# Sparse graph-attention stage: pair's first layer one step earlier, tile 10 alone, division ahead of the scores, tile 0 in halves

## The chip, the cores and the metric

One core of one Trainium2 chip runs the whole program in one launch. The metric is the device time of one execution in microseconds (us); before the change it is 409.18 (median of three runs, 408.86 to 409.63). Engines are called TensorE (PE, with its weight loads as PEld), VectorE (DVE), ScalarE (ACT), GpSimd (POOL) and SyncE (SP).

## What is computed

Two graph layers over 1354 nodes with 512 features, each followed by a residual and a layer norm. The change touches only the second layer with its residual and norm, which is, cut down:

```python
def _L1_gnn_ref(x, adj, W, a1, a2, W1, b1, W2, b2, W3, b3, W4, b4):
    Wh = einsum('nf,hfd->hnd', x, W)                  # 8 heads of 64
    e_src, e_dst = einsum('hnd,hd->hn', Wh, a1), einsum('hnd,hd->hn', Wh, a2)
    e = leaky_relu(e_src[:, :, None] + e_dst[:, None, :], 0.2)
    e = where(adj[None] > 0, e, -9e15)
    h = elu(einsum('hnm,hmd->hnd', softmax(e, -1), Wh))
    out = relu(transpose(h).reshape(n, -1) @ W1.T + b1)   # 512 -> 256
    out = relu(out @ W2.T + b2)                           # 256 -> 128
    out = relu(out @ W3.T + b3)                           # 128 -> 256
    return out @ W4.T + b4                                # 256 -> 512
x = layernorm(x + _L1_gnn_ref(x, adj, ...))
```

The adjacency is sparse (a handful of neighbours in a row), which the kernel uses.

## The kernel before

`front` (lines 195 on) is the first two stages: it reads adj, builds lists of neighbours, does the first graph layer and its norm, and writes one record of 528 floats a node (512 of Wh, 8 + 8 scores) to `rec_dram`. It ends some 231 us into the span. `layer1_sparse` (line 1514) is the third stage, the one that is changed. A dense fallback stands behind a flag and is not run with these inputs.

The nodes lie in NT = 11 tiles of 128 rows, numbered 0 to 10; the last has 74 rows. The edges of a tile are packed into CT = 6 chunks of 128 slots (4 in tile 10). For a tile t the work is:

- GpSimd gathers the records of the neighbours, one indirect DMA a chunk, into one of three buffers G (line 1584). From tile 3 on it first waits for the product on TensorE that last read that buffer (`sum_full`, line 1582).
- TensorE brings the rows' own scores to the slots and sums the weights (`to_slots`, lines 1821 and 1826); VectorE copies them out (`take_here`, 1680 and 1682).
- VectorE makes the scores (`scores`, 1690 to 1694, which wait for the records), ScalarE the exponential (1636), VectorE three bf16 parts of the weights (1699 to 1702, "weight parts" below) and the long product of the records with the weights (`weigh`, 1705, 3072 elements a partition), and the 0/1 matrix of slots to rows (`make_slots`, 1673), which ScalarE casts (`flatten`, 1629).
- TensorE multiplies slots and records (`gather_up`, 1843, 12 matmul instructions, 8 in tile 10; "the product of tile t on TensorE"). VectorE divides (`divide`, 1713). ScalarE and VectorE make the ELU (1650, 1651, 1653, `join` 1719).
- TensorE turns the result by four transposes (`flip`, 1835), ScalarE copies it (1624).
- The four dense layers run for a pair of tiles at once: the first with 16 matmul instructions of 256 columns, the second with 4, the third with 4 (all of them line 1810, each followed by a bias and relu on ScalarE, 1617), the fourth with 4 a tile (1889).
- VectorE adds b4 to the residual input (1789), adds the layers' result (`residual`, 1723) and takes the statistics (1725, 1726). `variance` (1730) and `normalise` (1737 to 1742) wait on a power on GpSimd between them (1592). Tiles 0 to 7 are normalised together, 8, 9 and 10 each by itself. SyncE stores tiles 0 to 7 at once (1606), then 8, 9 and 10 (1606, 1608).

The order on each engine is written out by hand, as a loop over steps s. Each engine runs its own list in order, and semaphores join them. Step s holds, before the change: tile s's product and tile s+1's scores, tile s-1's division and ELU, tile s-2's join and flip. Pair g (tiles 2g and 2g+1; the last group, g = 4, has three tiles, 8, 9 and 10) has its first layer in the even step 2g+4 and layers two to four in the odd step 2g+5; its residuals are in step 2g+6. The loop's last step on TensorE and ScalarE is 13.

```python
                if s < NT:
                    weigh(s)
                    if s + 1 < NT:
                        make_slots(s + 1)
                    take_here(s + 1)
                    if s + 1 < NT:
                        scores(s + 1)
                if 1 <= s <= NT:
                    divide(s - 1)
```

## Time and profile before

| what | us |
|---|---|
| median of three runs | 409.18 |
| the profiled execution's own time | 407.14 |
| its span, first to last instruction | 405.3 |
| start of the third stage's block | 231 |
| weight parts of tile 6 written (L1702) | 312.46 |
| product of tile 10 on TensorE ends | 366.07 |
| store of tiles 0 to 7 issued | 382.66 |
| last store issued | 395.69 |

Over the span TensorE is busy for 321.5 us (79%), VectorE for 271.8 (67%), GpSimd for 203.4 (50%), ScalarE for 164.9 (41%). These shares are averages over three stages; what limits the third is read from its own stretches. In a row of the timeline the idle time of the engine ahead of the instruction, and what ended it, stands in square brackets; "xN" is a number of merged instructions. A start-to-start distance in the chain of waits is the time that a piece takes there, queueing included.

### The profile page before, as it was taken

Reading aid. Unit: us, or ns where it says so; the run is one execution under the profiler, and the core shown is the slowest. Engines: PE = TensorE matmul, PEld = TensorE weight load, DVE = VectorE, ACT = ScalarE, POOL = GpSimd, SP = SyncE. Lnnn points to the kernel's source line nnn. Section 1 sums busy time; section 2 is a strip of 40 time slices with the busy share of each in tenths; the row PEclk is TensorE's granted clock in tenths of the full one; section 3 lists DMA queues with packets and bytes.
Section 4 is the critical chain, followed back from the end, with each engine's and each line's share of the span. In section 5 each row is a group of like instructions: output and inputs, shape, how many; then the busy total and the mean of one; then the engine's idle time right before and its main releaser. Section 6 shows DMA issues by size and latency. Waiting matters only on the chain. (4 is left out here: it accounts for less than half of the span.)

```text
span 405.3 us, 5349 instructions
## 1 busy us (share of the span) xinstructions
PE 321.5 (79%) x1821; PEld 194.1 (48%) x1834; DVE 271.8 (67%) x655; ACT 164.9 (41%) x355; POOL 203.4 (50%) x169
## 2 busy tenths in 40 slices
PE   0479899999999999798765366758899899998840
PEld 0155456656665575653544243334565556564310
DVE  7884887447745785875675355576685989865570
ACT  2672765576556524250452051033343444434200
POOL 3777788788877200200001278888887886000110
PEclk9998999999999996898975855878899999999995
DMA  8874243244224211410330075656657565100141
GB/s 283 218 231 149 99 170 90 85 137 134 88 87 148 69 50 55 126 74 12 98 120 7 12 190 150 176 179 166 208 159 207 146 187 156 28 26 15 60 174 45
DMA packets 27066, 48.78 MB, mean 120 GB/s; under 512 B 10400, under 2 KB 11445, under 8 KB 27035
## 3 DMA queue, kind: packets, MB, share of 16 engines
q1 hardware_dynamic: 17150, 26.59, 19.9%
q0 software_dynamic: 8192, 18.96, 17.3%
q10 hardware_dynamic: 1692, 2.85, 1.9%
q8 instruction: 15, 0.25, 0.3%
q14 instruction: 17, 0.13, 0.1%
HBM read 37.08 MB, written 11.71 MB: 120 GB/s over the span
## 5 line engine op out<-in xcount | busy, mean ns | idle before, releaser
L403 POOL DMA_INDIRECT got<-in_adj,eidx x79 | 97.0, 1228 | 30.9 <-issue 23.8
L1584 POOL DMA_INDIRECT g_G<-node_records,nbr x64 | 90.6, 1416 | 19.9 <-issue 19.6
L1843 PE MATMUL Zg<-g_G,g_slots 128*128 128x512 f32 x128 | 64.2, 655 | 6.6 <-DVE g_G L1705 6.6
L654 PE MATMUL WP<-wcat,xT 128*128 128x264 f32 x176 | 42.9, 398 | 6.0 <-ACT xT L471 6.0
L1843 PEld LDWEIGHTS Zg<-g_G,g_slots 128*128 128x128 f32 x128 | 26.7, 212 | 37.5 <-issue 29.7
L654 PEld LDWEIGHTS WP<-wcat,xT 128*128 128x128 f32 x176 | 33.2, 194 | 13.2 <-ACT xT L471 7.9
L1705 DVE TENSOR_TENSOR g_G<-g_G,g_wgt 128x3072 f32<-128x3072 f32 (+1 forms) x11 | 35.8, 3254 | 0.0
L632 PE MATMUL FY<-mlpn,near 128*128 128x512 bf16 x112 | 29.8, 402 | 6.5 <-ACT mlpn L520 4.3
L866 DVE SCALAR_TENSOR_TENSOR nodes<-nodes,scale,ybuf 128x512 f32<-128x512 f32 x11 | 8.3, 756 | 36.0 <-ACT ybuf L490 36.0
L632 PE MATMUL FY<-xmid,near 128*128 128x512 bf16 x119 | 29.6, 400 | 0.4 <-issue 0.4
L632 PE MATMUL FY<-xlo,near 128*128 128x512 bf16 x119 | 29.3, 394 | 0.3 <-issue 0.2
L1592 POOL TENSOR_TENSOR stat<-stat,g_half 128x1 f32<-128x1 f32 (+1 forms) x4 | 3.3, 825 | 48.7 <-DVE stat L1730 48.7
L1617 ACT ACTIVATE g_o<-MPg,bias 128x256 f32<-128x256 f32 (+1 forms) x25 | 12.2, 496 | 32.6 <-PE MPg L1810 32.5
L632 PEld LDWEIGHTS FY<-mlpn,near 128*128 128x128 bf16 x121 | 12.0, 105 | 20.7 <-ACT mlpn L520 8.4
L490 ACT COPY ybuf<-FY 128x512 f32<-128x512 f32 x11 | 6.4, 585 | 35.9 <-PE FY L632 35.9
L1889 PE MATMUL OPg<-w4T,g_o 128*128 128x512 f32 x44 | 19.9, 597 | 1.2 <-ACT g_o L1617 1.2
L1810 PE MATMUL MPg<-g_encT,w1T 128*128 128x256 f32 (+1 forms) x80 | 19.9, 402 | 0.7 <-ACT g_encT L1624 0.7
L593 PE MATMUL MT<-identb,codes 128*128 128x128 bf16 x121 | 10.3, 244 | 12.4 <-DVE codes L840 12.4
L851 DVE MAX8 cand<-keys 128x8 f32<-128x339 f32 (+3 forms) x44 | 19.3, 500 | 0.4
L632 PEld LDWEIGHTS FY<-xlo,near 128*128 128x128 bf16 x121 | 12.2, 103 | 15.1 <-issue 2.9
L466 ACT ACTIVATE nodes<-nodes,stat 128x512 f32<-128x512 f32 x11 | 8.9, 813 | 25.1 <-DVE stat L882 25.1
L632 PEld LDWEIGHTS FY<-xmid,near 128*128 128x128 bf16 x121 | 12.2, 102 | 14.2 <-issue 2.5
(323 smaller groups left out, 590.0 us busy)
## 6 DMA issues: line engine op xcount, KB each, us to landing
adjt<-in_adj SPq DMA_DIRECT2D x10, 677.0 KB
node_records<-recb SPq DMA_DIRECT2D x10, 264.0 KB, 2.2
adj_x_rows<-ybuf ACTq DMA_DIRECT2D x10, 256.0 KB, 2.0
x_rows<-nodes SPq DMA_DIRECT2D x10, 256.0 KB
g_x<-x_rows SPq DMA_DIRECT2D x10, 256.0 KB, 3.9
nodes<-in_x SPq DMA_DIRECT2D x2, 1024.0 KB, 7.8
out<-g_x SPq DMA_DIRECT2D x1, 2048.0 KB
got<-in_adj,eidx POOLq DMA_INDIRECT x79
```

Of the source, the lines that this page charges most:

```text
L403: nc.gpsimd.indirect_dma_start(out=got[:, e:e + 1], out_offset=None, in_=adj.rearrange("a (b k) -> (a b) k", k=1), in_offset=bass.Indirect ...
L466: nc.scalar.activation(nodes[:, t, :], nodes[:, t, :], ACT.Identity, scale=stat[:, 3, t:t + 1], bias=stat[:, 2, t:t + 1]).then_inc(normed, 1)
L593: last = nc.tensor.transpose(MT[:, j * P:(j + 1) * P], codet[t % 2][:, j * P:(j + 1) * P], identb[:, :])
L632: last = nc.tensor.matmul(Y[:, :], near0[t % 2][:, j, :], xpart[n][:, j, :], start=(j == 0 and n == 0), stop=(j == NT - 1 and n == 2))
L654: last = nc.tensor.matmul(WP[:, half, 0:HR], rows[:, f, :], wcat[:, f, half * HR:(half + 1) * HR], start=(f == 0), stop=(f == FT - 1))
L851: top8 = nc.vector.max(cand[0:rows, 8 * k:8 * k + 8], keys[0:rows, c0:c1])
L1584: nc.gpsimd.indirect_dma_start(out=G[t % 3][:, c, :], out_offset=None, in_=v["rec_dram"], in_offset=bass.IndirectOffsetOnAxis(ap=nbr[:, t, ...
L1617: nc.scalar.activation(dst, MP[:, m[0] % 2, 0:w], ACT.Relu, bias=bias[:, b:b + 1]).then_inc(mm_used, 1)
L1705: TT(g[:, 0:n], g[:, 0:n], wgt[t % 2][:, 0:n, :].rearrange("p c (h d) -> p c h d", d=1) .to_broadcast([P, n, HEADS, DK]), ALU.mult).then_i ...
L1810: last = nc.tensor.matmul(MP[:, m[0] % 2, 0:w], l, r, start=(n == 0), stop=(n == len(terms) - 1))
L1843: last = nc.tensor.matmul(Z[:, t % 2, :], slots[t % 2][:, c, :], G[t % 3][:, c, 0:D], start=(c == 0), stop=(c == chunks(t) - 1))
L1889: last = nc.tensor.matmul(OP[:, t % 2, :], o3[:, f, j * P:(j + 1) * P], w4T[:, f, :], start=(f == 0), stop=(f == 1))
```

## The change

The tile numbers stay; the order changes, and group 4 is split.

- Groups are now (0,1), (2,3), ... (8,9) and (10) alone. The first layer of pair g moves from step 2g+4 to step 2g+3, the step in which its second tile is flipped; layers two to four move from 2g+5 to 2g+4, the residuals from the even step 2g+6 to the odd step 2g+5. Tile 10's first layer stands in step 12 ahead of the fourth layer of pair 4, its other layers in step 13.
- In odd steps TensorE's flip is ahead of `to_slots`.
- VectorE divides tile s-1 ahead of `take_here`, the addition of b4 and the scores of tile s+1; the weight parts are a function of their own, ahead of the product as before.
- Tile 0's scores, exponential and product are done in two halves of three chunks. The first three gathers signal a semaphore of their own (`rec_early`). TensorE's product of tile 0 starts on the first half.
- The transposes of the layers' weights are spread between the small matmuls at the stage's start (`turn_mlp`), `make_slots(0)` is moved ahead of the wait for them, and a one-column Exp (`warm`) stands first on ScalarE.
- The normalisation of tiles 0 to 7 moves to step 12, that of 8 and 9 to step 13 behind both residuals, that of 10 to step 14.

```diff
-    PAIRS = NT // 2
-    LASTSTEP = 2 * (PAIRS - 1) + 5
+    GROUPS = [range(g, min(g + 2, NT)) for g in range(0, NT, 2)]
+    LASTSTEP = NT + 2
+    EARLY = CT // 2
...
-                        bounds_check=N - 1, oob_is_err=False).then_inc(rec_in[t % 3], 16)
+                        bounds_check=N - 1, oob_is_err=False
+                    ).then_inc(rec_early if t == 0 and c < EARLY else rec_in[t % 3], 16)
...
+                act.wait_ge(args_ready, n)
+                nc.scalar.activation(wgt[t % 2][:, c0:c1, :], wgt[t % 2][:, c0:c1, :], ACT.Exp).then_inc(exp_ready, 1)
+
+            def elu(t):
...
             flatten(0)
+            weights(1, 0, 0, EARLY)
+            weights(2, 0, EARLY, CT)
             for s in range(LASTSTEP + 1):
-                if s < NT:
-                    act.wait_ge(args_ready, s + 1)
-                    nc.scalar.activation(wgt[s % 2][:, :, :], wgt[s % 2][:, :, :], ACT.Exp).then_inc(exp_ready, 1)
-                g = (s - 4) // 2
-                w = len(pair(g)) * P if 0 <= g < PAIRS else 0
-                if s % 2 and w:
+                if 1 <= s < NT:
+                    weights(s + 2, s, 0, CT)
+                first = GROUPS[(s - 3) // 2] if s % 2 and 3 <= s <= NT else ()
+                rest = GROUPS[(s - 4) // 2] if s % 2 == 0 and 4 <= s <= NT + 1 else ()
+                w = max(len(first), len(rest)) * P
+                if rest:
                     relu_out(o2[:, 0:w], w, 10)
                 if 2 <= s < NT + 2:
                     flip(s - 2)
-                if w:
-                    dst, b = (o3, 11) if s % 2 else (o1, 8)
+                if rest:
                     for k in range(2):
-                        relu_out(dst[:, k, 0:w], w, b + k)
-                if 1 <= s <= NT:
-                    t = s - 1
-                    act.wait_ge(h_ready, t + 1)
-                    nc.scalar.activation(neg, hs[t % 2], ACT.Relu, scale=-1.0).then_inc(elu_parts, 1)
-                    nc.scalar.activation(pos[t % 2], hs[t % 2], ACT.Relu).then_inc(elu_parts, 1)
-                    act.wait_ge(elu_parts, 3 * t + 2)
-                    nc.scalar.activation(ex[t % 2], neg, ACT.Exp, scale=-1.0).then_inc(elu_parts, 1)
+                        relu_out(o3[:, k, 0:w], w, 11 + k)
+                if s == NT:
+                    elu(NT - 1)
+                if first:
+                    for k in range(2):
+                        relu_out(o1[:, k, 0:w], w, 8 + k)
+                if s == NT + 1:
+                    for k in range(2):
+                        relu_out(o1[:, k, 0:P], P, 8 + k)
+                if s == NT + 2:
+                    relu_out(o2[:, 0:P], P, 10)
+                    for k in range(2):
+                        relu_out(o3[:, k, 0:P], P, 11 + k)
+                if 1 <= s < NT:
+                    elu(s - 1)
                 if s + 1 < NT:
                     flatten(s + 1)
...
+                if t == 0 and c0 == 0:
+                    dve.wait_ge(rec_early, 16 * EARLY)
+                else:
+                    dve.wait_ge(rec_in[t % 3], 16 * (CT * (t // 3) + chunks(t) - (EARLY if t % 3 == 0 else 0)))
...
+            dve.wait_ge(rows_ready, 1)
+            make_slots(0)
...
-            dve.wait_ge(rows_ready, 1)
-            make_slots(0)
             take_here(0)
-            scores(0)
+            scores(0, 0, EARLY)
+            weigh(1, 0, 0, EARLY)
+            scores(0, EARLY, CT)
+            weigh(2, 0, EARLY, CT)
+            weight_parts(0)
+            make_slots(1)
+            take_here(1)
+            scores(1, 0, CT)
...
-            for s in range(LASTSTEP + 2):
+            for s in range(1, LASTSTEP + 2):
                 if 2 <= s < NT + 2:
                     join(s - 2)
                 if s < NT:
-                    weigh(s)
+                    dve.wait_ge(exp_ready, s + 2)
+                    weight_parts(s)
+                    weigh(s + 2, s, 0, chunks(s))
                     if s + 1 < NT:
                         make_slots(s + 1)
+                if s <= NT:
+                    divide(s - 1)
+                if s < NT:
                     take_here(s + 1)
-                    if s + 1 < NT:
-                        scores(s + 1)
-                if 1 <= s <= NT:
-                    divide(s - 1)
                 if 0 <= s - 3 < NT:
                     t = s - 3
                     dve.wait_ge(x1_in[t], 16)
                     link(TT(x1[:, t, :], x1[:, t, :], b4bc[:, :], ALU.add))
-                if s % 2 == 0 and 0 <= (s - 6) // 2 < PAIRS:
-                    for t in pair((s - 6) // 2):
-                        residual(t)
-                        if t >= FIRSTNORM:
-                            variance(t - FIRSTNORM + 1)
-                        if t > FIRSTNORM:
-                            normalise(t - FIRSTNORM)
-                if s == FIRSTNORM + 4:
+                if s + 1 < NT:
+                    scores(s + 1, 0, CT)
+                if s == NT + 1:
+                    normalise(0)
+                done = GROUPS[(s - 5) // 2] if s % 2 and s >= 5 else GROUPS[-1] if s == NT + 3 else ()
+                for t in done:
+                    residual(t)
+                    if t >= FIRSTNORM:
+                        variance(t - FIRSTNORM + 1)
+                if s == NT:
                     variance(0)
-                    normalise(0)
-            normalise(NT - FIRSTNORM)
+                if s >= NT + 2:
+                    for t in done:
+                        normalise(t - FIRSTNORM + 1)
...
-                pe.wait_ge(prod_ready, t + 1)
+                pe.wait_ge(prod_ready, t + 2 if t else 1)
+                    if t == 0 and c == EARLY:
+                        pe.wait_ge(prod_ready, 2)
...
+            turn_mlp(0, 2)
...
+            turn_mlp(2, 5)
...
-            flip_blocks(nc, pe, v["mlp_jobs"], (MP[:, 0, :], MP[:, 1, :]), ident, mlp_full, mlp_used)
+            turn_mlp(5, len(v["mlp_jobs"]))
...
-            for s in range(LASTSTEP + 1):
-                if s < NT:
-                    to_slots(s + 1)
-                g = (s - 4) // 2
-                w = len(pair(g)) * P if 0 <= g < PAIRS else 0
-                if s % 2 and w:
-                    pe.wait_ge(mm_used, 5 * g + 2)
-                    dense([(w2T[:, f, :], o1[:, f, 0:w]) for f in range(2)], w)
-                if 2 <= s < NT + 2:
-                    flip(s - 2)
-                if s % 2 and w:
-                    pe.wait_ge(mm_used, 5 * g + 3)
-                    for k in range(2):
-                        dense([(w3T[:, k * P:(k + 1) * P], o2[:, 0:w])], w)
-                if s % 2 == 0 and w:
-                    pe.wait_ge(tr_used, pair(g)[-1] + 1)
-                    e = encT[g % 2]
-                    for k in range(2):
-                        dense([(w1T[:, f, k * P:(k + 1) * P], e[:, f, 0:w]) for f in range(FT)], w)
-                if s < NT:
-                    gather_up(s)
-                if s % 2 and w:
-                    pe.wait_ge(mm_used, 5 * g + 5)
-                    for j, t in enumerate(pair(g)):
-                        if t >= 2:
-                            pe.wait_ge(out_used, t - 1)
-                        for f in range(2):
-                            last = nc.tensor.matmul(OP[:, t % 2, :], o3[:, f, j * P:(j + 1) * P], w4T[:, f, :],
-                                                    start=(f == 0), stop=(f == 1))
-                        last.then_inc(out_full, 1)
+            gather_up(0)
+            to_slots(1)
+            for s in range(1, LASTSTEP + 1):
+                if s % 2:
+                    if 2 <= s < NT + 2:
+                        flip(s - 2)
+                    if s < NT:
+                        to_slots(s + 1)
+                    if 3 <= s <= NT:
+                        first_layer((s - 3) // 2)
+                    if s < NT:
+                        gather_up(s)
+                    if s == NT + 2:
+                        second_layer(len(GROUPS) - 1)
+                        third_layer(len(GROUPS) - 1)
+                        fourth_layer(len(GROUPS) - 1)
+                else:
+                    g = (s - 4) // 2
+                    if s < NT:
+                        to_slots(s + 1)
+                    if g >= 0:
+                        second_layer(g)
+                    if 2 <= s < NT + 2:
+                        flip(s - 2)
+                    if g >= 0:
+                        third_layer(g)
+                    if s < NT:
+                        gather_up(s)
+                    if s == NT + 1:
+                        first_layer(len(GROUPS) - 1)
+                    if g >= 0:
+                        fourth_layer(g)
```

## Rows read from the trace of the kernel before

**Rows 1.** Windows: length; PE, PEld, DVE, ACT, POOL busy; clock; DMA share, GB/s.

```profile
327.70:341.00 13.30, 13.30 (x78) 8.01 (x77) 11.40 (x26) 4.22 (x9) 10.86 (x9) 1.00 0.59 161
```

**Rows 2.** Timeline, GpSimd and VectorE: start us, duration, what, idle before.

```profile
300.26 4.07 POOL L1584 DMA_INDIRECT g_G<-node_records,nbr  x1 [0.30 <-issue]
...
306.85 0.21 DVE L1690 TENSOR_TENSOR g_wgt<-g_G,g_here 128x48 f32<-128x48 f32 x1 [2.28 <-DMA g_G<-node_records,nbr]
...
340.69 1.00 POOL L1584 DMA_INDIRECT g_G<-node_records,nbr  x1 [0.30 <-issue]
```

**Rows 3.** Timeline, VectorE, tile 2's first score and product.

```profile
263.58 0.21 DVE L1690 TENSOR_TENSOR g_wgt<-g_G,g_here 128x48 f32<-128x48 f32 x1 [3.88 <-DMA g_G<-node_records,nbr]
...
268.74 3.35 DVE L1705 TENSOR_TENSOR g_G<-g_G,g_wgt 128x3072 f32<-128x3072 f32 x1
```

**Rows 4.** Timeline, VectorE, from step 6's residuals into step 7.

```profile
319.08 0.69 DVE L1723 TENSOR_TENSOR g_x<-OPg,g_x 128x512 f32<-128x512 f32 x1
...
322.42 0.69 DVE L1719 SCALAR_TENSOR_TENSOR g_enc<-g_ex,g_pos 128x512 f32<-128x512 f32 x1
323.03 0.18 DVE L1699 CAST g_wgtb<-g_wgt 128x48 bf16<-128x48 f32 x1
...
323.84 3.35 DVE L1705 TENSOR_TENSOR g_G<-g_G,g_wgt 128x3072 f32<-128x3072 f32 x1
...
328.33 0.27 DVE L1690 TENSOR_TENSOR g_wgt<-g_G,g_here 128x48 f32<-128x48 f32 x1
...
329.22 0.68 DVE L1713 TENSOR_TENSOR g_hs<-Zg,g_rden 128x512 f32<-128x512 f32 x1
```

**Rows 5.** Chain of waits in order of time: start us, us, engine and line.

```profile
336.29 0.43 PE SBg L1821 x18
...
337.67 3.46 PE MPg L1810 x16
341.12 5.15 PE Zg L1843 x12
346.27 0.43 PE SBg L1821 x18
...
354.97 3.43 PE OPg L1889 x8
```

**Rows 6.** Timeline, ScalarE, step 6: ELU's start and the next exponential.

```profile
318.48 0.63 ACT L1650 ACTIVATE g_neg<-g_hs 128x512 f32<-128x512 f32 x1 [0.32 <-DVE g_hs L1713]
...
320.92 0.24 ACT L1636 ACTIVATE g_wgt<-g_wgt 128x48 f32<-128x48 f32 x1
```

**Rows 7.** Timeline, VectorE and SyncE, the end.

```profile
391.38 0.68 DVE L1723 TENSOR_TENSOR g_x<-OPg,g_x 128x512 f32<-128x512 f32 x1
...
394.35 0.15 DVE L1737 TENSOR_TENSOR small<-stat 128x1 f32<-128x1 f32 x1
...
395.69 0.26 SPq L1608 DMA_DIRECT2D out<-g_x  x1
```

**Rows 8.** Busy time in two stretches, and two of TensorE's products in the timeline.

```profile
279.20:281.80 2.60, 1.52 (x41) 1.28 (x39) 2.60 (x2) 0.59 (x1) 2.60 (x1) 1.00 0.67 194
288.90:291.40 2.50, 0.90 (x36) 0.88 (x36) 2.29 (x6) 0.64 (x2) 1.89 (x3) 1.00 0.83 232
...
281.81 7.11 PE L1843 MATMUL Zg<-g_G,g_slots 128*128 128x512 f32 x12 [1.09 <-DVE g_G L1705]
...
295.37 5.31 PE L1843 MATMUL Zg<-g_G,g_slots 128*128 128x512 f32 x12
```

**Rows 9.** Weight loads grouped by line; flip and copy in the chain of waits.

```profile
L1810 PEld LDWEIGHTS MPg<-g_o,w3T 128*128 128x128 f32 x12 | 2.0, 189 | 1.2 <-ACT g_o L1617 1.1
...
372.90 0.45 PE TRg L1835 x4
...
373.37 0.59 ACT g_encT L1624
```

**Rows 10.** Timeline, ScalarE's table load ahead of tile 0's exponential.

```profile
241.78 1.28 ACT L1636 ACT_TABLE_LOAD   x1
```

More of the change, by code:

```diff
@@ L88, in program @@
         spare_nums = []
[L89 removed]
+        INDIRECT = ("f_gathered", "f_rows_in", "f_row_in", "f_ys_in", "f_scattered", "g_rec_in0", "g_rec_in1", "g_rec_in2",
+                    "g_rec_early")
         def sem(stack, name):
@@ L1547, in layer1_sparse @@
         neg = sb("neg", [P, D])[:, :]
+        warm = sb("warm", [P, 1])[:, :]
         hs, pos, ex = ([sb(f"{n}{k}", [P, D])[:, :] for k in range(2)] for n in ("hs", "pos", "ex"))
-        encT = [sb(f"encT{k}", [P, FT, 3 * P]) for k in range(2)]
-        o1, o3 = sb("o1", [P, 2, 3 * P]), sb("o3", [P, 2, 3 * P])
-        o2 = sb("o2", [P, 3 * P])[:, :]
+        encT = [sb(f"encT{k}", [P, FT, 2 * P]) for k in range(2)]
+        o1, o3 = sb("o1", [P, 2, 2 * P]), sb("o3", [P, 2, 2 * P])
+        o2 = sb("o2", [P, 2 * P])[:, :]
         half = sb("half", [P, NT])[:, :]
@@ L1572, in layer1_sparse @@
         norms = ((0, FIRSTNORM),) + tuple((t, t + 1) for t in range(FIRSTNORM, NT))
-        pair = lambda g: range(2 * g, NT if g == PAIRS - 1 else 2 * g + 2)
         block = ctx.enter_context(nc.Block())
@@ L1629, in flatten, with weights @@
                 nc.scalar.copy(slotsb[t % 2][:, :, :], slots[t % 2][:, :, :]).then_inc(flat_ready, 1)
+            def weights(n, t, c0, c1):
+                act.wait_ge(args_ready, n)
+                nc.scalar.activation(wgt[t % 2][:, c0:c1, :], wgt[t % 2][:, c0:c1, :], ACT.Exp).then_inc(exp_ready, 1)
+            def elu(t):
+                act.wait_ge(h_ready, t + 1)
+                nc.scalar.activation(neg, hs[t % 2], ACT.Relu, scale=-1.0).then_inc(elu_parts, 1)
+                nc.scalar.activation(pos[t % 2], hs[t % 2], ACT.Relu).then_inc(elu_parts, 1)
+                act.wait_ge(elu_parts, 3 * t + 2)
+                nc.scalar.activation(ex[t % 2], neg, ACT.Exp, scale=-1.0).then_inc(elu_parts, 1)
+            nc.scalar.activation(warm, ident[:, 0:1], ACT.Exp)
             keep_blocks(nc, act, v["mlp_jobs"], (MP[:, 0, :], MP[:, 1, :]), mlp_full, mlp_used)
             flatten(0)
+            weights(1, 0, 0, EARLY)
+            weights(2, 0, EARLY, CT)
             for s in range(LASTSTEP + 1):
-                if s < NT:
-                    act.wait_ge(args_ready, s + 1)
-                    nc.scalar.activation(wgt[s % 2][:, :, :], wgt[s % 2][:, :, :], ACT.Exp).then_inc(exp_ready, 1)
-                g = (s - 4) // 2
-                w = len(pair(g)) * P if 0 <= g < PAIRS else 0
-                if s % 2 and w:
+                if 1 <= s < NT:
[4 more added lines that the diff above has]
+                if rest:
                     relu_out(o2[:, 0:w], w, 10)
@@ L1845, in gather_up, with turn_mlp, first_layer, second_layer @@
                 last.then_inc(sum_full, 1)
+            def turn_mlp(n0, n1):
+                for n in range(n0, n1):
+                    if n >= 2:
+                        pe.wait_ge(mlp_used, n - 1)
+                    for k, b in enumerate(v["mlp_jobs"][n][0]):
+                        last = nc.tensor.transpose(MP[:, n % 2, k * P:(k + 1) * P], b, ident[:, :])
+                    last.then_inc(mlp_full, 1)
+            def first_layer(g):
+                w = len(GROUPS[g]) * P
+                pe.wait_ge(tr_used, GROUPS[g][-1] + 1)
+                for k in range(2):
+                    dense([(w1T[:, f, k * P:(k + 1) * P], encT[g % 2][:, f, 0:w]) for f in range(FT)], w)
+            def second_layer(g):
+                w = len(GROUPS[g]) * P
+                pe.wait_ge(mm_used, 5 * g + 2)
+                dense([(w2T[:, f, :], o1[:, f, 0:w]) for f in range(2)], w)
+            def third_layer(g):
+                w = len(GROUPS[g]) * P
+                pe.wait_ge(mm_used, 5 * g + 3)
+                for k in range(2):
+                    dense([(w3T[:, k * P:(k + 1) * P], o2[:, 0:w])], w)
+            def fourth_layer(g):
+                pe.wait_ge(mm_used, 5 * g + 5)
+                for j, t in enumerate(GROUPS[g]):
+                    if t >= 2:
+                        pe.wait_ge(out_used, t - 1)
+                    for f in range(2):
+                        last = nc.tensor.matmul(OP[:, t % 2, :], o3[:, f, j * P:(j + 1) * P], w4T[:, f, :],
+                                                start=(f == 0), stop=(f == 1))
+                    last.then_inc(out_full, 1)
+            turn_mlp(0, 2)
             pe.wait_ge(ext_ready, 1)
```

30 lines of the change are left out of this document (13 added, 17 removed).

## The prediction, made before the changed kernel was run

> **What bounds the kernel now.** The windows come first: in the last full steps TensorE is busy in all of 13.30 us at clock 1.00, with VectorE at 11.40 and GpSimd at 10.86 [rows 1]. So three engines are within a fifth of each other, and the question is which is last where. The timeline of the gathers answers for the first half. A gather takes 1.00 us and the next follows 0.30 later; one that meets the long product of L1705 takes 4.07 [rows 2]. A tile thus costs GpSimd 6 x 1.30 + 3.07 = 10.9 us. Its gathers never wait, and tile 6's scores still wait for a landing at 306.85 [rows 2]. From there TensorE is the bound. Reading the chain of waits, a step with a first layer lasts from 336.29 to 346.27 = 9.98 us, the next, with layers 2 to 4, from 346.27 to 358.40 = 12.13 (354.97 + 3.43) [rows 5]: 22.1 a pair, against 21.8 for GpSimd. The gathers end at 341.7 [rows 2], long before the end. Behind tile 10's product the chain is serial, through the three-tile group, until the last store is issued at 395.69 [rows 7]; 9.6 us more close the span.
>
> Below, s is a step and t a tile, and times are on the clock of the one profiled execution (span 405.3, its own time 407.14, 2.04 below the median 409.18 of the three runs). Differences are worked out there and taken from the median. A change by 0.2% (0.8 us) is about what a measurement of this kernel can tell from none.
>
> **Tile 0 in halves, weights turned early, warm.** Tile 0's product starts some 4 us earlier in its first half. I cost that at nothing either way: tile 1's scores wait for GpSimd's last gather of tile 1, which moves only by what the product blocks. The one long product becomes two; blocked time is 3.07 if it goes by length, 6.1 if each half blocks like a whole one [rows 2], so the bounds are 0 and +3.1, and I take 0, as the rows tie the block to the product's length. The table load (1.28 us [rows 10]) now lies ahead of the weights' copies, where ScalarE has nothing else; uncovered it would cost 1.28 before the first product, again behind the gathers. The new semaphore adds no instruction.
>
> **Division ahead of the scores.** In step 1 the scores of tile 2 start at 263.58 but its product only at 268.74 [rows 3]: division stood behind the scores, and ScalarE's ELU and cast ahead of the exponential. After, division, ELU and cast fall into the wait for the records. What is left is scores 0.89, join 0.61, parts 0.81 = 2.3 [rows 4], so the product starts near 266.1, 2.6 earlier. But it then blocks tile 3's gathers instead of tile 4's. The count of blocks ahead of tile 6's landing is six either way, so 306.85 stays. What is late next is VectorE: residuals move to odd steps, so in step 5 two of them (319.08 to 322.42 = 3.34 [rows 4]) stand between scores and join. Weight parts of tile 6: 306.85 + 0.89 + 3.34 + 0.61 + 0.81 = 312.5. That is where they are written now as well (312.46 in the table of the profile), so this part alone brings nothing at that point.
>
> **The first layer a step earlier.** At 312.5 TensorE starts step 6 as before, but pair 1's first layer (3.46 [rows 5]) is done, in time in which it had waited. From there steps alternate 12.13, 9.98: step 7 starts at 324.6, step 8 at 334.6, step 9 at 346.7, step 10 at 356.7. VectorE must keep up. From its weight parts in an even step to those of the next step: product, slots, take_here 4.5 (323.84 to 328.33), scores 0.89, division 0.60, addition of b4 0.7, join 0.61, parts 0.81, and 0.4 for the exponential = 8.5 [rows 4], under 12.13. In an odd step ScalarE sets it: flip and slots matmuls 1.4, first layer 3.46, relu 0.5, then 2.7 from ELU's start to the exponential's end (318.48 to 321.16 [rows 6]), parts 0.9 = 9.0, against 9.98. So TensorE still decides, with 1 us to spare. GpSimd's wait in front of tile 10's gathers (product 7 complete) moves to about 334.6, where it costs 1 us of the 10 that those records have to spare. SP's loads of x1 wait for the same products and are needed two steps later.
>
> Step 10 has only tile 10's eight matmuls and no slots for an eleventh tile. Its product starts 3.1 after the step, at 359.8, and ends at 363.2 (8/12 of 5.15); now it ends at 366.07 (in the table too). Layer four of pair 3 ends at 366.7.
>
> **The end.** Flip and copy of tile 9, 0.45 + 0.59 + gaps = 1.1 [rows 9]: 367.8. First layer of pair 4: 371.3. Relu 0.5, second layer, flip, third up to the product's place (346.27 + 0.89 to 349.82, 2.7): 374.5. The alone tile's first layer is new: 16 matmuls of 128 columns. The flip row, with the same columns, gives 4 in 0.45, so 1.8, and 2.0 with gaps between; the weight load takes 0.189 each [rows 9], so at most 3.0. I take 2.0, the row with the same columns. 376.5. Layer four of pair 4, 3.43: 380.0. Tile 10: 4 + 4 + 4 matmuls, two relus: 383.6. VectorE: residual 8 starts at 378.3, residual 9 ends with its variance at 381.9, two normalisations (1.25 each, as 394.35 to 395.69 less the issue [rows 7]) end at 384.4. Normalising tiles 0 to 7 lies before that, near 372 to 376, covered by layers 1 to 3; without that cover it would put 4.5 us in front of residual 8. So VectorE is the later one. From residual 10 to the store 391.38 to 395.69 = 4.3 less tile 9's interleaved 0.46 = 3.85 [rows 7]: store at 388.25, 7.45 us earlier. Output of 2 MB leaves earlier still, so the 9.6 behind the last issue stay.
>
> **The clock.** Step 5 ends near 309.8 and step 6 starts at 312.5. With 0.9 us of tiny slot matmuls that is 3.5 us of hardly any work. The trace shows both outcomes: 1.52 us busy in 279.2 to 281.8, and the product that followed took 7.11; 0.90 busy in 288.9 to 291.4, and the next took 5.31 [rows 8]. So the price is 0 or 1.80; mine is the longest such stretch, so I take 1.80. The sum: -7.45 + 1.80 = -5.65, 403.5 us. The Trainium skill (TensorE: Matmul & The Clock Gate, "Why this matters for your kernels") wants no idle gaps between bursts, or the array drops to half rate; by it this stall costs more than its length, and the sum is the 403.5, against 401.7 without. The rows bear it out in one of two places.
>
> **Rivals.** Forecast, 0.45: as summed, 402.6 to 404.8.
>
> The clock stays at its upper level, 0.24: -7.45, 401.7, down to 400.8 if residual and normalisation interleave better. For it: the second of the rows 8.
>
> A tighter loop, 0.21: the ScalarE chain of odd steps, 9.0 against 9.98, runs over by 0.5 in steps 5, 7 and 9 (+1.5), or the alone tile's layers go at the weight load's rate (+1.0 and 0.6 in layers two and three). With both, -5.65 + 3.1 = -2.6, 406.6. Against it: TensorE's slack is measured from uncontended rows.
>
> No change, 0.04: both of these, and the two half products block GpSimd by +3.1 and step 6 starts that much later; -5.65 + 3.1 + 3.1 = +0.5, 409.7.
>
> Slower, 0.06: TensorE's clock falls at every stall. Its steps 6, 8, 10 and 12 each open with tiny matmuls, and a wait of over 1 us in front of each would make the low stretch of [rows 8] four times and not once. Price: four falls of 1.80 and three further waits of 1 us or more, -7.45 + 7.2 + 3.0 = +2.8, 412.0. It decides from where the odd-step chain is over 11 us (2 more than summed). Against it: in the present steps of that length the clock stays at 1.00 [rows 1]. That the change does not do what it says would be a three-tile group in effect, tile 10 waiting behind pair 4; the order of TensorE's queue leaves no room for that.
>
> **Numbers.** Likeliest 403.5. The range 400.8 to 406.6 takes in forecast, upper clock and tighter loop. Faster 0.90, same 0.04, slower 0.06.
>
> **What would show it.** Right: tile 2's product near 266; weight parts of tile 6 near 312.5; steps of 12.1 and 10.0 at TensorE from there; tile 10's product ending near 363 to 365; store of tiles 0 to 7 near 376 (before 382.66); last store 388 to 390. Wrong: tile 6's records landing later than 308 (halves block more); TensorE waiting for weight parts in steps 8 or 10; a second fall of the clock after 315; the alone tile's first layer over 3 us; or last store after 394.9.

## The result, and the profile after

The changed kernel takes 397.85 us (median of 5 runs, 392.72 to 400.41) against 408.86 for the kernel before (5 runs, 405.69 to 409.63). The ratio is 0.972 (95% interval 0.966 to 0.977), about 11 us less. Forecast were 403.5 and a range from 400.8, so the change brings nearly twice what was forecast and lies below the range.

One warning stands ahead of the comparison. The profiled execution of the changed kernel is its shortest, 392.72 (span 391.1), and a part of that belongs to no edit: the third stage begins at 224.82, and at 230.94 before, in code that is the same in both. Columns in the windows are the length, then the busy time of PE, PEld, DVE, ACT and POOL, the granted clock, the DMA share and GB/s. The windows of that stretch show what differs, first the changed kernel, then the one before.

```profile
20.00:200.00 180.00, 162.42 (x907) 103.81 (x907) 126.75 (x331) 98.34 (x229) 97.02 (x81) 1.00 0.35 113
```

```profile
20.00:200.00 180.00, 163.55 (x876) 103.31 (x890) 121.83 (x316) 92.31 (x218) 96.08 (x81) 0.95 0.31 104
```

The clock was 1.00 there in one and 0.95 in the other. A second profile of the changed kernel has 0.95 as well, its third stage begins at 230.97, and its span is 397.3. Over all 14 profiles of this study that stage begins at 224.82 to 231.14. So from here on every time called **relative** is counted from the stage's first instruction on GpSimd. Between the three profiles of the changed kernel the last store then differs by 0.3 us.

Scores and weight parts of tile 6, VectorE's timeline of the changed kernel:

```profile
298.96 0.21 DVE L1715 TENSOR_TENSOR g_wgt<-g_G,g_here 128x48 f32<-128x48 f32 x1 [3.05 <-DMA g_G<-node_records,nbr]
...
299.78 0.68 DVE L1747 TENSOR_TENSOR g_x<-OPg,g_x 128x512 f32<-128x512 f32 x1
...
303.12 0.69 DVE L1743 SCALAR_TENSOR_TENSOR g_enc<-g_ex,g_pos 128x512 f32<-128x512 f32 x1
...
304.41 0.21 DVE L1725 TENSOR_TENSOR g_wgtb<-g_wrest,g_wgtb 128x48 bf16<-128x48 f32 x1
304.54 3.35 DVE L1730 TENSOR_TENSOR g_G<-g_G,g_wgt 128x3072 f32<-128x3072 f32 x1
```

The records land at 74.14 relative (298.96 - 224.82), before at 75.91 (306.85 - 230.94) [rows 2]. Two residuals stand between scores and join, as forecast: 3.34 us. TensorE waits for the last weight part, and then its steps follow one another. Its timeline has the wait, the chain of waits the steps:

```profile
304.68 0.60 PE L1856 MATMUL SBg<-g_wgtb,g_slotsb 128*128 128x8 bf16 x18 [1.97 <-DVE g_wgtb L1725]
```

```profile
304.68 0.60 PE SBg L1856 x18
...
313.55 3.43 PE OPg L1915 x8
316.98 0.44 PE TRg L1870 x4
...
327.01 0.43 PE SBg L1856 x18
...
339.15 0.44 PE TRg L1870 x4
...
349.18 0.28 PE SBg L1856 x12
...
352.13 3.43 PE Zg L1880 x8
355.56 3.44 PE OPg L1915 x8
359.00 0.45 PE TRg L1870 x4
...
367.44 2.02 PE MPg L1845 x16
369.47 1.73 PE OPg L1915 x4
```

Steps 6 to 9 last 12.30, 10.03, 12.14 and 10.03 (12.13 and 9.98 before [rows 5]), and the first layer of tile 10, alone in its group, 2.02 for 2.0. There is no long product in step 6: the wait of 1.97 did not bring the clock down. The windows behind it:

```profile
304.00:306.00 2.00, 1.32 (x38) 1.30 (x39) 1.93 (x4) 0.00 (x0) 1.69 (x2) 1.00 0.89 289
306.00:308.00 2.00, 1.87 (x11) 1.45 (x10) 2.00 (x2) 1.02 (x2) 2.00 (x1) 1.00 0.49 174
```

The end, on VectorE and SyncE, which answers to [rows 7]:

```profile
377.24 0.68 DVE L1747 TENSOR_TENSOR g_x<-OPg,g_x 128x512 f32<-128x512 f32 x1
...
379.77 0.16 DVE L1761 TENSOR_TENSOR small<-stat 128x1 f32<-128x1 f32 x1 [0.72 <-POOL stat L1596]
...
381.12 0.26 SPq L1612 DMA_DIRECT2D out<-g_x  x1
```

From residual 10 to the store are 3.88 (forecast 3.85). The last store is issued at 156.30 relative, 164.75 before, and 9.98 follow where 9.61 did. Steps and end are as summed; the start of step 6, the clock and the base are not.

### The profile page after: what moved, and what is told of

It reads as the page before. It is cut to its first block and busy times, and to the rows that moved or that the text cites. A ratio compares the mean times of both kernels' runs of the same rounds, so it can differ in the third digit from the quotient of the medians.

```text
span 391.1 us, 5419 instructions
## 1 busy us (share of the span) xinstructions
PE 313.6 (80%) x1858; PEld 194.7 (50%) x1858; DVE 271.2 (69%) x660; ACT 165.9 (42%) x362; POOL 201.4 (52%) x169
## 5 line engine op out<-in xcount | busy, mean ns | idle before, releaser
L1587 POOL DMA_INDIRECT g_G<-node_records,nbr x64 | 87.8, 1373 | 21.5 <-issue 18.8
L1880 PE MATMUL Zg<-g_G,g_slots 128*128 128x512 f32 x128 | 60.4, 624 | 6.2 <-DVE g_G L1730 6.2
L1880 PEld LDWEIGHTS Zg<-g_G,g_slots 128*128 128x128 f32 x128 | 25.5, 202 | 34.4 <-issue 31.0
L633 PE MATMUL FY<-mlpn,near 128*128 128x512 bf16 x121 | 31.7, 400 | 5.9 <-ACT mlpn L521 4.3
L1730 DVE TENSOR_TENSOR g_G<-g_G,g_wgt 128x3072 f32<-128x3072 f32 (+2 forms) x12 | 36.0, 2996 | 0.6 <-ACT g_wgt L1635 0.6
L1621 ACT ACTIVATE g_o<-MPg,bias 128x256 f32<-128x256 f32 (+1 forms) x30 | 13.4, 455 | 42.3 <-PE MPg L1845 42.3
L633 PE MATMUL FY<-xmid,near 128*128 128x512 bf16 x121 | 28.3, 382 | 0.0
L633 PE MATMUL FY<-xlo,near 128*128 128x512 bf16 x121 | 27.9, 379 | 0.0
L1845 PE MATMUL MPg<-g_encT,w1T 128*128 128x256 f32 (+1 forms) x96 | 22.2, 388 | 0.9 <-ACT g_encT L1626 0.7
L1845 PEld LDWEIGHTS MPg<-g_encT,w1T 128*128 128x128 f32 x96 | 17.8, 202 | 3.8 <-ACT g_encT L1626 0.9
```

Of the source, the lines that this page charges most:

```text
L633: last = nc.tensor.matmul(Y[:, :], near0[t % 2][:, j, :], xpart[n][:, j, :], start=(j == 0 and n == 0), stop=(j == NT - 1 and n == 2))
L1587: nc.gpsimd.indirect_dma_start(out=G[t % 3][:, c, :], out_offset=None, in_=v["rec_dram"], in_offset=bass.IndirectOffsetOnAxis(ap=nbr[:, t, ...
L1621: nc.scalar.activation(dst, MP[:, m[0] % 2, 0:w], ACT.Relu, bias=bias[:, b:b + 1]).then_inc(mm_used, 1)
L1730: TT(g, g, wgt[t % 2][:, c0:c1, :].rearrange("p c (h d) -> p c h d", d=1) .to_broadcast([P, c1 - c0, HEADS, DK]), ALU.mult).then_inc(prod_ ...
L1845: last = nc.tensor.matmul(MP[:, m[0] % 2, 0:w], l, r, start=(n == 0), stop=(n == len(terms) - 1))
L1880: last = nc.tensor.matmul(Z[:, t % 2, :], slots[t % 2][:, c, :], G[t % 3][:, c, 0:D], start=(c == 0), stop=(c == chunks(t) - 1))
```

## The experiments

Where a time is given it comes with the ratio to the kernel before and its 95% interval; the table has the milestones of each profile. r1 to r4 ran on one chip, r5 to r8 on a second and r9 to r12 on a third, where the kernel before took 408.86, 407.92 and 409.45 us as the median. A difference of times over r1 can thus be off by some 1 us for r5 to r9; the last store in the table is the better measure.

### The same kernels again

Both kernels again unchanged, with times in the first pair; then before twice more and changed once more.

**r2, kernel before.** 

> The kernel before once more, nothing edited. Theory (front is luck): third stage's start 226 to 233 us, third stage up to the last store 164.8 +- 1, ratio 1.000 +- 0.005. Rival: start 231 +- 0.5 as in the first profile.

**r1, changed kernel.** 

> The changed kernel once more, nothing edited. Theory (front is luck): the stage that is changed began at 224.8 us in the first profile against 230.9 before, with TensorE's clock at its upper level all through 20 to 200 us; as no instruction of the front differs, this profile should show a start of 228 to 232 us and clock falls in the front again, and the third stage (start to last store) again 156.3 +- 1. Rival (the front is faster for good): start again 225 +- 1. The times: ratio to before 0.972 +- 0.005 by either.

**r10, kernel before.** 

> The kernel before, a third profile. Theory (before the change some executions have a clock fall in steps 5 to 7 that costs up to 3.2 us at the last store): the last store either at 164.8 +- 0.5 with TensorE's clock at 1.00 from 60 us of the stage on, or at 166 to 169 with a stretch at 0.5 behind that point; nothing else. The stage's start anywhere in 224 to 231 us, earlier with fewer falls in the front.

**r12, kernel before.** 

> The kernel before, a fourth profile. Theory as for the third: last store at 164.8 +- 0.5 with the clock at 1.00 from 60 us of the stage on, or at 166 to 169 with a fall behind that point.

**r11, changed kernel.** 

> The changed kernel, a third profile. Theory: last store 156.4 +- 0.3 with the clock at 1.00 through step 6, or 157.5 to 158.5 with a fall there (its wait in front of step 6 is 2.0 us). Start of the stage 224 to 231 us.

Measured: r1 397.54 us, 0.971 (0.966 to 0.976); r2 409.38, 0.995 (0.990 to 1.001); r10 410.66, r12 407.63 and r11 399.25, single times without an interval. The milestones, in us relative to the stage's start (worked out from the timelines):

| profile | stage starts | tile 6's scores | tile 6's product | product 10 ends | last store | behind it |
|---|---|---|---|---|---|---|
| before | 230.94 | 75.91 | 81.44 | 135.14 | 164.75 | 9.61 |
| r12, before | 230.86 | 74.16 | 79.75 | 135.61 | 165.23 | 9.31 |
| r2, before | 229.88 | 75.66 | 81.26 | 138.36 | 167.98 | 9.34 |
| r10, before | 229.73 | 75.65 | 81.24 | 139.83 | 169.45 | 9.32 |
| changed | 224.82 | 74.14 | 79.72 | 130.74 | 156.30 | 9.98 |
| r1, changed | 230.97 | 73.95 | 79.82 | 130.85 | 156.41 | 9.92 |
| r11, changed | 231.14 | 74.23 | 80.03 | 131.06 | 156.61 | 9.85 |
| r3, tile 0 whole | 229.77 | 75.19 | 80.81 | 133.25 | 158.81 | 10.02 |
| r5, division back | 230.50 | 73.74 | 80.64 | 132.95 | 158.51 | 10.19 |
| r9, layers only | 227.66 | 74.54 | 81.87 | 138.18 | 163.74 | 9.80 |
| r4, halves only | 227.87 | 73.19 | 78.43 | 134.38 | 164.00 | 9.53 |
| r6, division only | 230.35 | 74.43 | 76.73 | 134.32 | 163.93 | 9.42 |
| r8, three tiles | 228.32 | 74.39 | 80.10 | 132.52 | 163.91 | 9.67 |
| r7, residuals first | 228.14 | 74.91 | 77.30 | 128.49 | 154.05 | 9.81 |

The changed kernel repeats itself to 0.3 us, as expected of r1 and r11. The kernel before does not: its last store lies at 164.75 and 165.23 in two profiles and at 167.98 and 169.45 in two, where 164.8 +- 1 was expected of r2. TensorE's timeline and the windows of r2 show the worse outcome:

```profile
289.33 0.64 PE L1821 MATMUL SBg<-g_wgtb,g_slotsb 128*128 128x8 bf16 x18 [3.14 <-DVE g_wgtb L1702]
```

```profile
288.00:290.00 2.00, 0.67 (x25) 0.67 (x26) 1.79 (x6) 0.35 (x2) 1.41 (x2) 0.76 0.89 270
290.00:292.00 2.00, 2.00 (x24) 1.88 (x21) 2.00 (x1) 0.55 (x1) 1.98 (x1) 0.50 0.67 209
292.00:294.00 2.00, 2.00 (x6) 1.58 (x5) 1.65 (x4) 0.03 (x1) 1.70 (x2) 0.50 0.04 8
```

At step 4 TensorE waits 3.14 for tile 4's weight parts, and the first layer of pair 0 that follows runs at 0.50, the lower of the two clock levels (1.2 GHz). In the profile on which the prediction was made the clock had already fallen in step 3 (tile 3's product, 7.11 us in [rows 8]; 5.42 in r2). That fall was free: TensorE came to step 4 later and waited only 1.60 there,

```profile
290.52 0.61 PE L1821 MATMUL SBg<-g_wgtb,g_slotsb 128*128 128x8 bf16 x18 [1.60 <-DVE g_wgtb L1702]
```

and the clock did not fall again. r12 is like it (tile 3's product 7.11, wait 1.39), r10 is like r2 (5.42 and 3.11, and one more fall near 120 relative). The mean of the four last stores is 166.85. In the changed kernel the first layer of pair 0 stands in step 3 and fills that wait: 0.64 us are the most that is left of it in its three profiles.

The four also differ in what tile 6's scores wait for. In the first they wait 2.28 for the records, whose last gather had met tile 5's product [rows 2]. In the other three GpSimd is through with tile 6 at 70.1 to 70.2 relative (73.39 in the first), and the scores wait for nothing but VectorE itself, which came late. VectorE's timeline of r2:

```profile
299.44 0.69 DVE L1719 SCALAR_TENSOR_TENSOR g_enc<-g_ex,g_pos 128x512 f32<-128x512 f32 x1 [2.95 <-ACT g_ex L1653]
...
305.54 0.28 DVE L1690 TENSOR_TENSOR g_wgt<-g_G,g_here 128x48 f32<-128x48 f32 x1
```

### Tile 0 whole again

```diff
-            weights(1, 0, 0, EARLY)
-            weights(2, 0, EARLY, CT)
+            weights(1, 0, 0, CT)
...
-            scores(0, 0, EARLY)
-            weigh(1, 0, 0, EARLY)
-            scores(0, EARLY, CT)
-            weigh(2, 0, EARLY, CT)
+            scores(0, 0, CT)
+            weigh(1, 0, 0, CT)
```

> The changed kernel with tile 0 whole. Theory (the halves shorten what GpSimd loses: in the first profiles it lost 2.3 us through tile 0's halves and the casts beside them, 3.1 with one product): tile 6's records land about 1 us later against the stage's start than the 74.1 of the changed kernel, last store 157.3, ratio to before 0.975. Rival (the price of blocks is the phase of the products, which the division fixes; halves do nothing): 74.1 and 156.3 as they are.

Measured: 401.04 us, 0.983 (0.976 to 0.990), 3.5 over r1. Tile 6's records land 1.1 later, as expected, and the last store is 2.4 later where about 1 was expected. GpSimd's and VectorE's timelines show where the 1.1 begins. Changed kernel, then r3:

```profile
235.19 1.84 POOL L1587 DMA_INDIRECT g_G<-node_records,nbr  x1 [0.31 <-issue]
...
238.64 1.68 POOL L1587 DMA_INDIRECT g_G<-node_records,nbr  x1 [0.30 <-issue]
```

```profile
237.69 1.76 DVE L1730 TENSOR_TENSOR g_G<-g_G,g_wgt 128x1536 f32<-128x1536 f32 x1 [0.29 <-ACT g_wgt L1635]
```

```profile
244.08 2.96 POOL L1587 DMA_INDIRECT g_G<-node_records,nbr  x1 [0.30 <-issue]
...
258.19 4.07 POOL L1587 DMA_INDIRECT g_G<-node_records,nbr  x1 [0.31 <-issue]
```

Two halves of 1.76 us hold the gathers up by 0.84 + 0.68 = 1.52. The whole product costs them 1.96 here and 2.76 in the kernel before (one gather of 3.76). What a product costs depends on where the gather then stands: 3.07 where the gather begins with it (258.19, product from 258.03), 2.64 where it begins 0.6 behind it. The part of the gather's cycle that has passed when the gather meets the product is not lost, and two short products give it twice. The gathers of tiles 0 to 6 lose 17.01 us here (the sum of their times over 1.00) and 15.71, 16.11 and 16.28 in the three profiles of the changed kernel; the last of them ends at 72.28 relative against 70.96, 71.33 and 71.54. That accounts for the 1.1.

One thing more changes with the halves. In the changed kernel TensorE's `to_slots(1)` stands behind tile 0's product, so with tile 0 whole VectorE waits for it, and tile 1's scores start at 25.72 relative, 3.5 later than in the first profile of the changed kernel (22.25) and 3.65 later than before (22.07). VectorE, r3:

```profile
255.13 0.21 DVE L1701 RECIPROCAL g_rden<-SBg 128x8 f32<-128x8 f32 x1 [7.29 <-PE SBg L1858]
```

So r3 tells what the halves are worth in the changed order, not in the one before.

The other 1.3 of the last store come with the clock. TensorE waits 2.35 at step 6, not much more than the 1.97, 2.15 and 2.27 of the three profiles of the changed kernel, and here the clock falls:

```profile
310.00:312.00 2.00, 1.28 (x38) 1.26 (x39) 1.93 (x4) 0.00 (x0) 1.51 (x2) 1.00 0.93 331
312.00:314.00 2.00, 2.00 (x10) 1.51 (x9) 2.00 (x2) 1.00 (x2) 2.00 (x1) 0.70 0.57 188
314.00:316.00 2.00, 2.00 (x5) 1.25 (x4) 2.00 (x5) 1.11 (x4) 1.70 (x2) 0.50 0.26 38
```

So the fall that was forecast for step 6 exists, but did not happen in the three profiles of the changed kernel.

### The halves alone, on the kernel before

```diff
-            scores(0)
+            scores(0, 0, EARLY)
+            product(1, 0, 0, EARLY)
+            scores(0, EARLY, CT)
+            product(2, 0, EARLY, CT)
```

(with the two exponentials, the semaphore and TensorE's wait as in the change.)

> The kernel before with tile 0 in halves alone. Theory: tile 6's records land 0.5 to 1.5 us earlier than 75.9 after the stage's start, and the last store, behind TensorE's queue, 0 to 1 us earlier than 164.8; ratio 0.998. My prediction's own term: 0. Rival (halves are the 1.8 us that the landing gained): landing at 74.1, last store 163.

Measured: 406.53 us, 0.995 (0.991 to 0.999). Tile 6's scores start at 73.19, 1.0 to 2.7 ahead of the kernel before, and all the gathers together lose 23.30 where its four profiles lose 26.16 to 26.76. Tile 6's scores don't wait for records here; GpSimd is through with tile 6 at 69.22, though it waited 2.27 for a buffer ahead of tile 5's gathers. The last store gains 1 against the better pair of those four, 2.9 against their mean.

### The order of the division

Division back behind the scores in the changed kernel (r5), and division ahead of them in the kernel before (r6):

```diff
-                if s <= NT:
-                    divide(s - 1)
                 if s < NT:
                     take_here(s + 1)
+                if s + 1 < NT:
+                    scores(s + 1, 0, CT)
+                if s <= NT:
+                    divide(s - 1)
```

**r5.** 

> The changed kernel with division behind take_here and the next scores again. Theory (division ahead starts each product 2 to 3 us after its landing, so that the products block GpSimd at the same phase): tile 2's product starts 4 to 5 us after its scores instead of 2.3, tile 6's records land near 75 after the stage's start (changed kernel 74.0 and 74.1), TensorE's step 6 starts 1 to 2 us later, last store 157.5 to 158.5 instead of 156.4. My prediction costed this edit at nothing: then 156.4.

**r6.** 

> The kernel before with the division ahead alone. Theory: landing of tile 6 moves from 75.7 to 75.9 to about 75, but the residuals then still stand in even steps and TensorE still owes three first layers and the three-tile end, so the last store comes 0.5 to 1.5 us earlier than 164.8, ratio 0.997. Rival (division is the large part of the gain): last store 161 or less.

Measured: r5 400.03 us, 0.980 (0.975 to 0.984), 2.5 over r1 and 2.1 later at the last store; r6 404.69, 0.991 (0.988 to 0.995). VectorE's timelines of tile 2, r5 and then the changed kernel:

```profile
262.69 0.21 DVE L1715 TENSOR_TENSOR g_wgt<-g_G,g_here 128x48 f32<-128x48 f32 x1 [3.85 <-DMA g_G<-node_records,nbr]
...
263.52 0.68 DVE L1737 TENSOR_TENSOR g_hs<-Zg,g_rden 128x512 f32<-128x512 f32 x1
266.08 0.69 DVE L1743 SCALAR_TENSOR_TENSOR g_enc<-g_ex,g_pos 128x512 f32<-128x512 f32 x1 [1.88 <-ACT g_ex L1642]
...
267.88 3.35 DVE L1730 TENSOR_TENSOR g_G<-g_G,g_wgt 128x3072 f32<-128x3072 f32 x1
```

```profile
256.19 0.21 DVE L1715 TENSOR_TENSOR g_wgt<-g_G,g_here 128x48 f32<-128x48 f32 x1 [1.79 <-DMA g_G<-node_records,nbr]
...
257.09 0.68 DVE L1743 SCALAR_TENSOR_TENSOR g_enc<-g_ex,g_pos 128x512 f32<-128x512 f32 x1
...
258.49 3.35 DVE L1730 TENSOR_TENSOR g_G<-g_G,g_wgt 128x3072 f32<-128x3072 f32 x1
```

From score to product are 2.30 with the division ahead (2.3 forecast) and 5.19 with it behind, where the join waits 1.88 for ELU. Tile 6's scores start no later for that (73.74), as forecast in the prediction and against the 75 expected here. They no longer wait for the records: GpSimd is through with tile 6 at 69.76, as one product fewer falls ahead of its last gather. But TensorE comes to step 4 at 59.16, 3.6 later than in the changed kernel (55.56), and to step 6 at 81.33, 1.3 later than its mean (79.86, 79.96 and 80.17), now without waiting there. It waits 0.57 at step 8: together 1.9 of the 2.1 by which the last store is later. In r6 TensorE waits 2.31 at step 7, and the clock falls behind it; with that the last store is at 163.93, where 0.5 to 1.5 ahead of 164.8 was expected.

### The layers alone

The changed kernel with tile 0 whole and the division back, the edits of r3 and r5 together.

> The changed kernel with tile 0 whole and division behind the scores: what is left is the first layer a step earlier, tile 10 alone and the start of the stage. Theory (additive parts): landing of tile 6 near 75.5 as before, weight parts of tile 6 at 82 to 83, product of tile 10 ends 132.5 to 134 (+1.7 with a clock fall at step 6), last store 158.5 to 160 (against 164.8 before, 156.4 changed), ratio 0.983. So the layers and the end should be 5 to 6 of the 8.4 us. Rival (the parts only work together): last store 162 or later.

Measured: 402.96 us, 0.987 (0.980 to 0.994). The last store at 163.74 is far from the 158.5 to 160 that adding up the parts had given; the rival's 162 or later came. VectorE and then TensorE, step 8:

```profile
327.32 0.21 DVE L1714 TENSOR_TENSOR g_wgt<-g_G,g_here 128x48 f32<-128x48 f32 x1 [3.60 <-DMA g_G<-node_records,nbr]
...
328.15 0.68 DVE L1736 TENSOR_TENSOR g_hs<-Zg,g_rden 128x512 f32<-128x512 f32 x1
...
329.47 0.69 DVE L1746 TENSOR_TENSOR g_x<-OPg,g_x 128x512 f32<-128x512 f32 x1
...
334.46 3.35 DVE L1729 TENSOR_TENSOR g_G<-g_G,g_wgt 128x3072 f32<-128x3072 f32 x1
```

```profile
334.60 0.64 PE L1853 MATMUL SBg<-g_wgtb,g_slotsb 128*128 128x8 bf16 x18 [2.59 <-DVE g_wgtb L1724]
```

The scores wait 3.60 for tile 8's records, and behind them stand division and two residuals, 6.3 us to the last weight part. TensorE waits 2.59, and the clock is at 0.50 in the next 4 us. From step 6's start to the end of product 10 are 56.2 instead of 50.9. In r5, with the same order of division and residuals but tile 0 in halves, the records of tile 8 land 2.5 sooner against the stage's start (97.19 for 99.66) and TensorE waits only 0.57 there. So it takes both, the late records and the division behind the scores.

### Tile 10 back in the last group

```diff
-    GROUPS = [range(g, min(g + 2, NT)) for g in range(0, NT, 2)]
+    GROUPS = [range(0, 2), range(2, 4), range(4, 6), range(6, 8), range(8, NT)]
```

(tiles of 384 columns, first layer of the last group in step 12 behind the flip of tile 10, the rest in step 13.)

> The changed kernel with tiles 8, 9 and 10 as one group of 384 columns behind tile 10's flip again. Theory by the chain: fourth layer of pair 3 ends at 134.2 after the stage's start, 22.8 from there to the last store as in the kernel before and 0.5 for one flip more: 157.5, that is 1.1 later than the changed kernel. Rival (the split is the main part of the gain behind step 6): 160 or later.

Measured: 403.68 us, 0.989 (0.985 to 0.993), 6.1 over r1, and 7.5 at the last store, so the rival came and not the 157.5 of the theory. Two falls of the clock are in it: one in step 6 behind a wait of 2.16, about as long as in the changed kernel, which puts the end of product 10 at 132.52, 1.6 late, and one behind the wait for tile 10's join. TensorE's timeline and the windows:

```profile
367.81 0.66 PE L1873 MATMUL TRg<-ident,g_enc 128*128 128x128 f32 x4 [3.11 <-DVE g_enc L1745]
...
369.14 6.84 PE L1848 MATMUL MPg<-g_encT,w1T 128*128 128x384 f32 x16 [0.67 <-ACT g_encT L1628]
```

```profile
368.00:370.00 2.00, 1.33 (x6) 0.78 (x6) 1.83 (x7) 0.59 (x1) 0.05 (x1) 0.65 0.02 4
370.00:372.00 2.00, 2.00 (x5) 1.09 (x4) 2.00 (x6) 0.00 (x0) 0.00 (x0) 0.50 0.00 0
```

With tile 10 alone, the first and second layers of pair 4 lie over its division, ELU and join. With three tiles only the fourth layer of pair 3 does, and TensorE waits.

### Residuals ahead of the scores

```diff
-                if s + 1 < NT:
-                    scores(s + 1, 0, CT)
...
                 for t in done:
                     residual(t)
...
+                if s + 1 < NT:
+                    scores(s + 1, 0, CT)
```

> The changed kernel with the residuals of odd steps ahead of the next tile's scores, in the wait for its landing. Theory (step 6 is bound by landing + scores + two residuals + join + parts, and TensorE waits 2.0 us there): weight parts of tile 6 are written 3.3 us earlier, TensorE's wait at step 6 goes, last store 154.3 +- 0.5, ratio to before 0.967. Rival (the stage is then bound by GpSimd's gathers or by VectorE in steps 8 and 10): last store stays within 0.5 of 156.4.

Measured: 395.36 us, 0.960 (0.953 to 0.966), 2.2 under r1: the shortest of all, though its four times lie between 390.01 and 398.45. The residuals now use the wait for tile 6's records, VectorE:

```profile
299.70 0.69 DVE L1747 TENSOR_TENSOR g_x<-OPg,g_x 128x512 f32<-128x512 f32 x1
...
303.05 0.21 DVE L1715 TENSOR_TENSOR g_wgt<-g_G,g_here 128x48 f32<-128x48 f32 x1
...
305.44 3.35 DVE L1730 TENSOR_TENSOR g_G<-g_G,g_wgt 128x3072 f32<-128x3072 f32 x1
```

Tile 6's product starts at 77.30 instead of 79.7 to 80.0, TensorE goes into step 6 without a wait, and the last store is at 154.05, against 156.44 as the mean of the three profiles of the changed kernel, as its theory had it (154.3).

## Why the prediction was right and where it failed

**The steps of TensorE and the end: right.** 50.9 us from the weight parts of tile 6 to the end of tile 10's product (304.62 to 355.56), where 312.5 to 363.2 = 50.7 were forecast; 25.6 from there to the last store, where 25.05 were. The store of tiles 0 to 7 is issued at 142.88 relative, which is 373.8 on the clock of before, for "near 376". Tile 10's product ends at 130.7 to 131.1 and the last store is issued at 156.3 to 156.6; "363 to 365" and "388 to 390" are 132.1 to 134.1 and 157.1 to 159.1 relative, so both come ahead of their signs. No step 8 or 10 waits for weight parts. The tighter loop did not come: the odd steps' chain of ScalarE stayed under TensorE's.

**"The clock": the step that failed, twice.** First, 1.80 were charged to the changed kernel for a fall in step 6, and none of its three profiles has it. Over all profiles, TensorE's waits of more than 1 us for weight parts in steps 4 to 8, or for tile 10's join, were followed by: up to 1.60 us, no fall; 2.59, 3.11, 3.11 and 3.14, a fall each time; between them 1.97, 2.15 and 2.27 (the changed kernel) without one, 2.16 (r8), 2.31 (r6) and 2.35 (r3) with one. So 0.24 for "the clock stays" was too little against 0.45; the rows gave no reason for more than even odds. The length of one wait does not decide it, as in other steps the clock fell behind shorter ones: in r1 behind 1.71 for tile 2's product, in step 3 of the kernel before behind 1.09 [rows 8], and in r10 behind 1.16 for weight parts in step 9. Not settled is what does, there and among the six.

Second, the same chance was never put to the kernel before. The difference was worked out against one profile, which happened to have its fall where it cost nothing, and was then taken from a median that lay 2.04 above that profile's own time. The kernel's four profiles have their last stores at 166.85 in the mean, 2.1 later than that one. The change takes that risk away, as the long wait at step 4 is gone. The Trainium skill (TensorE: Matmul & The Clock Gate, "Why this matters for your kernels") wants no long idle gaps between bursts of matmuls. By the four longest waits it holds, and the six in the middle show both. It speaks for the change here, where the prediction had used it only against.

**"Tile 0 in halves ... I take 0": mis-sized.** The landing of tile 6 comes 1.1 sooner with the halves than without (r3); alone they start tile 6's scores 1 or more sooner (r4). The bounds, 0 and +3.1, left out a gain, though that loop is bounded by GpSimd up to tile 6 in the changed kernel. The block goes by the product's length less what of the gather's cycle has passed: a gather ends 4.2 behind the start of a product of 3.35 and 2.6 behind that of one of 1.76. The weights turned early and `warm` were costed at nothing too, and no run has them alone.

**"Division ... brings nothing at that point": right for the start of the scores, wrong behind it.** It costs 2.1 to undo (r5). Undone, it lets TensorE start step 4 3.6 later; steps 4 and 5 then run without a wait, and the 2 us that TensorE otherwise waits at step 6 take up only a part of it. The sum had looked at tile 6's landing alone. And "the count of blocks ... is six either way" was read in the one profile of the kernel before in which tile 5's product meets tile 6's last gather; in its other three the count is five, and tile 6's scores don't wait for a landing. The changed kernel has five whole products and the two halves there. There the forecast's picture of the kernel before was one outcome of several.

**The sum.** Forecast was -7.45 without a fall. Found in the last store, mean against mean, are 156.44 - 166.85 = -10.4, and behind the last store 0.5 more (9.9 against 9.4): -9.9. The additional 3 are 2.1 of the base, and 1.6 by which TensorE starts step 6 sooner (80.0 in the mean of the three for 81.56), less 0.7 in the steps and the end. Of the 1.6, r3 gives 1.1 to the halves; the rest stays open, as tile 6's scores start anywhere from 74.16 to 75.91 before. The remaining 1 or so to the measured 11 lies within the interval and within the first stages' time, which differs by up to 6.3 between profiles. Against the forecast itself, -5.65, the fall that did not come is another 1.8.

**The parts together.** By the times, the halves, the division and the layers alone multiply to 0.995 x 0.991 x 0.987 = 0.973, the whole is 0.971: within the intervals they add up. By the profiles they do not, since each part alone ends at 163.7 to 164.0, 0.8 to 1.0 ahead of the better profile before. Four profiles with falls in different places can't decide this. Shown is that, within the changed kernel, the last store comes 2.4, 2.1 and 7.5 later without the halves, the division or the single tile (r3, r5, r8, one profile each; 3.5, 2.5 and 6.1 by the times over r1), part of it in r3 and r8 the falls that come with their removal.

The rival "slower" had its mechanism right and its frequency wrong: waits with falls came at step 6 in r3 and r8, at step 7 in r6, at step 8 in r9 and at tile 10's join in r8, none from step 4 on in the changed kernel. That GpSimd waits in front of tile 10's gathers came too, and cost nothing.

## What to carry to other kernels

A time difference worked out from one profile needs the clock's history of that profile: look for every fall of the granted clock in it, ask which were free, and profile the kernel more than once before calling it the base. A change that fills a wait of TensorE is worth the wait and the chance of the fall behind it. On an engine that works in order, put work whose inputs are there ahead of the instruction that waits for a transfer; that was the division, and with the residuals (r7) the last store came 2.4 us sooner still.

## What was not expected of the hardware

- The same code from 20 to 200 us ran at a granted clock of 1.00 once and 0.95 in two other profiles, which moves the third stage's start by 6.1 us.
- A gather that begins behind the start of a 3.35 us product of VectorE and meets it ends 4.2 us behind that start, whether it began 0.15 or 2.1 us behind it: 249.34 to 253.56 and 258.49 to 262.72 in the changed kernel, and the same in all 14 profiles.
- A fall of the clock early enough can be free and even keep a dearer one away: 7.11 for 5.42 in step 3 and then no fall in step 4, in two of the four profiles of the kernel before; the other two have it the other way round.
